# Split products in 64-column halves, the first normalisation on ScalarE, and another order of the turn

**Profiler page.** One profiled execution on the slowest core, in us unless ns is written; L12 is line 12 of the kernel. 1 busy time (PEld: TensorE's weight loads), 2 busy tenths in 40 slices (PEclk: granted clock), 3 DMA queues, 4 the chain that ended last, 5 costly groups with the idle time before them and its releaser, 6 DMA issues.

```text
span 4634.6 us, 177112 instructions
## 1 busy us (share of the span) xinstructions
PE 4480.7 (97%) x66308; PEld 3357.1 (72%) x66308; DVE 3677.7 (79%) x9894; ACT 3134.1 (68%) x5758; POOL 2078.8 (45%) x2190
## 2 busy tenths in 40 slices
PE   5999999999999999999999999999999999999998
PEld 3777777777777777777777777777777777777776
DVE  6878878887888788878887888788878887888785
ACT  3666666666666666666666666667666666676665
POOL 2444444444444444444444444444444444444444
PEclk9999999999999999999999999999999999999999
DMA  3433333333333333333333333333333333333332
GB/s 74 83 74 69 69 82 74 69 70 81 74 69 71 81 73 69 72 80 73 69 73 80 73 69 74 80 72 69 74 79 72 69 74 80 72 69 74 80 72 43
DMA packets 373104, 339.23 MB, mean 73 GB/s; under 512 B 191724, under 2 KB 372972, under 8 KB 373069
## 3 DMA queue, kind: packets, MB, share of 16 engines
q1 hardware_dynamic: 370168, 337.12, 34.7%
q10 hardware_dynamic: 2900, 1.61, 0.1%
HBM read 40.92 MB, written 19.27 MB: 13 GB/s over the span
## 4 chain that ended last, share of the span: by engine, by line
PE 42%; SPq 27%; DVE 17%; issue 8%; DMA 5%; DVEq 1%; ACT 0%; POOL 0%; POOLq 0%; ACTq 0%
SPq L292 14%; PE mm L371 14%; SPq L287 12%; PE ps_s L427 10%; PE ps_o L451 7%; PE mm L488 7%; DVE xhat L759 5%; DMA x_in<-in_x 4%; DVE that L759 2%; DVE prob L777 2%; PE ps_pt L436 2%; DVE st L750 2%; DVE rowsum L794 2%; PE mm L382 1%; DVE tT_low L856 1%
## 5 line engine op out<-in xcount | busy, mean ns | idle before, releaser
L672 ACT ACTIVATE hT<-mm,drop 128x392 f32<-128x392 f32 x1536 | 850.7, 587 | 425.6 <-PE mm L371 405.8
L488 PE MATMUL mm<-w2s,hT 128*64 128x96 f32 x24576 | 1124.2, 248 | 1.5 <-ACT hT L672 1.4
L488 PEld LDWEIGHTS mm<-w2s,hT 128*64 128x64 f32 x24576 | 1051.2, 137 | 86.8 <-issue 82.1
L1013 POOL TENSOR_TENSOR yb<-yb,b2s 128x384 f32<-128x384 f32 x512 | 586.4, 1145 | 1053.9 <-ACT yb L605 1053.7
L1021 POOL TENSOR_TENSOR yb<-yb,gate 128x384 f32<-128x384 f32 x512 | 535.5, 1046 | 581.8 <-DVE gate L890 551.7
L427 PE MATMUL ps_s<-kd,q 128*64 128x196 f32 x6144 | 617.2, 334 | 95.2 <-DMA kd<-k 77.4
L605 ACT ACTIVATE yb<-mm 128x384 f32<-128x384 f32 x512 | 251.0, 490 | 533.8 <-PE mm L488 533.8
L427 PEld LDWEIGHTS ps_s<-kd,q 128*64 128x64 f32 x6144 | 410.9, 135 | 238.6 <-issue 130.3
L371 PE MATMUL mm<-tT_high,w_high 97*128 97x392 f16 x1536 | 514.1, 335 | 3.7 <-ACT hT L672 1.7
L371 PE MATMUL mm<-tT_high,w_low 97*128 97x392 f16 x1536 | 505.1, 329 | 0.0
L371 PE MATMUL mm<-tT_low,w_high 97*128 97x392 f16 x1536 | 505.0, 329 | 0.0
(11 more groups left out here) (123 smaller groups left out, 7936.2 us busy)
## 6 DMA issues: line engine op xcount, KB each, us to landing
vd<-v SPq DMA_DIRECT2D x512, 384.0 KB, 6.1
kd<-k SPq DMA_DIRECT2D x512, 147.0 KB, 2.9
x_in<-in_x SPq DMA_DIRECT2D x384, 42.0 KB
xr<-in_x SPq DMA_DIRECT2D x384, 42.0 KB
out<-acc SPq DMA_DIRECT2D x384, 42.0 KB
x_in<-in_x SPq DMA_DIRECT2D x128, 21.0 KB
xr<-in_x SPq DMA_DIRECT2D x128, 21.0 KB
out<-acc SPq DMA_DIRECT2D x128, 21.0 KB
```

Source lines behind the costliest of these rows:

```text
L488: ins = nc.tensor.matmul(ps[lanes, t * C:(t + 1) * C], hT[:, e * EC + j, tokens], w2s[:, e * EC + j, :], start=(j == 0), stop=(j == EC - 1))
L672: nc.scalar.activation(hT[:, n, 0:T], mm[bank(f"up{n}")][:, 0:T], ACT.Gelu, scale=drop[:, 1:2]).then_inc(gelu_done, 1)
L1013: nc.gpsimd.tensor_tensor(yb[e][:, :, :], yb[e][:, :, :], b2s[:, e:e + 1, :].broadcast_to([LANES, TILES, C]), ALU.add).then_inc(biased_don ...
```

**Starting point.**

- median of 3 runs: 4646.16 us (4643.88 to 4649.11)
- profiled execution, its own time: 4636.5 us
- span of its trace: 4634.6 us
- granted TensorE clock: 0.999 of full
- PE busy with matmuls: 4480.7 us, 97% of the span, 66308 matmuls
- PE weight loads: 3357.1 us, 72%
- DVE: 3677.7 us, 79%
- ACT: 3134.1 us, 68%
- POOL: 2078.8 us, 45%
- xhat on DVE (L759): 372.0 us in 512 instructions

**Computes.**

```python
def reference(x, L0_conv_w_qkv, L0_conv_pos_emb, L0_conv_w_out, L0_conv_b_out, L0_ffn_gate_w, L0_ffn_gate_b,
              L0_ffn_w1, L0_ffn_b1, L0_ffn_w2, L0_ffn_b2):          # x: (16, 56, 56, 96) float32
    # _L0_conv_ref: shifted 7x7-window attention, 12 heads of 32, on the channel-normalised x
    x = jnp.roll(x, shift=(-DISP, -DISP), axis=(1, 2))
    q, k, v = jnp.split(x @ w_qkv.T, 3, axis=-1)                    # each cut into 64 windows of 49 tokens an image
    dots = jnp.einsum('bhwid,bhwjd->bhwij', q, k) * scale
    dots = dots + pos_emb[rel[:, :, 0], rel[:, :, 1]] + mask
    attn = jax.nn.softmax(dots, axis=-1)
    out = jnp.einsum('bhwij,bhwjd->bhwid', attn, v)                 # heads joined, windows put back
    out = jnp.roll(out @ w_out.T + b_out, shift=(DISP, DISP), axis=(1, 2))
...
    # _L0_ffn_ref: four experts of 96 -> 384 -> 96, each token keeps its two best
    probs = jax.nn.softmax(jnp.einsum('bsd,de->bse', x, gate_w) + gate_b, axis=-1)
    masked = probs * mask                                           # mask: the TOP_K = 2 largest
    masked = masked / (jnp.sum(masked, axis=-1, keepdims=True) + 1e-09)
    h = jax.nn.gelu(jnp.einsum('bsd,edh->ebsh', x, w1) + b1[:, None, None, :], approximate=False)
    y = jnp.einsum('ebsh,ehd->ebsd', h, w2) + b2[:, None, None, :]
    out = jnp.einsum('bse,ebsd->bsd', masked, y)
...
    x = x + _L0_conv_ref(_ln_c(x), ...)
    t = _to_tokens(x)
    t = t + _L0_ffn_ref(_ln_t(t), ...)
    return _from_tokens(t, x)
```

**Modification.**

`product` takes a number of parts. With two parts each of its three passes is issued as two matmuls of 64 columns, one for each half of the output partitions, and so has the form of the products that already work in halves. Nine of the eighteen query, key and up products of a turn are done so (up1, up2, up3, up5, up6, up10, up11, k0, q0). The order of PE's turn is another: work in halves stands next to other work in halves, so that PE goes from 128 columns to 64 or back 8 times a turn. The orders of the other engines and `RING` follow. The first normalisation moves from DVE to ACT, as `x * rs - mean * rs` with the second term made on POOL by two small operations. The arithmetic of the products is unchanged.

```diff
-RING = (("up8", 0), ("q0", 3), ("k1", 3), ("down1", 0), ("k2", 3), ("out", 1), ("up9", 0), ("down2", 0), ("q1", 3),
-        ("q2", 3), ("v0", 3), ("up10", 0), ("up11", 0), ("v1", 3), ("v2", 3), ("T2", 1), ("v3", 3), ("down3", 0),
-        ("up0", 1), ("up1", 1), ("up2", 1), ("T1", 4), ("gate", 1), ("down0", 1), ("up3", 1), ("up4", 1), ("up5",
-        1), ("up6", 1), ("k0", 4), ("up7", 1))
+RING = (("q2", 3), ("up4", 0), ("down0", 0), ("up5", 0), ("up6", 0), ("up7", 0), ("up8", 0), ("up9", 0), ("up10",
+        0), ("up11", 0), ("out", 1), ("down1", 0), ("v0", 3), ("down2", 0), ("v1", 3), ("v2", 3), ("v3", 3), ("T1",
+        4), ("T2", 1), ("down3", 0), ("k0", 4), ("gate", 1), ("k1", 4), ("k2", 4), ("up0", 1), ("up1", 1), ("q0",
+        4), ("up2", 1), ("up3", 1), ("q1", 4))
...
+                if valid(d + 4):
+                    load_x(d + 4)
                 if valid(d + 2):
                     value_blocks(d + 2)
                     load_residual(d + 2)
                 if valid(d + 4):
-                    load_x(d + 4)
-                if valid(d + 3):
-                    key_blocks(d + 3)
+                    key_blocks(d + 4)
...
-            def product(out, weights, inputs, start=True, stop=True):
-
+            def product(out, weights, inputs, parts):
+
+                width = 128 // parts
                 for n, (w, x) in enumerate(((0, 0), (0, 1), (1, 0))):
-                    ins = nc.tensor.matmul(out, weights(w), inputs(x), start=start and n == 0, stop=stop and n == 2)
+                    for part in range(parts):
+                        r = slice(width * part, width * part + width)
+                        ins = nc.tensor.matmul(out[r, :], weights(w)[:, r], inputs(x), start=n == 0, stop=n == 2)
                 return ins
...
-            def project(s, name, col):
+            def project(s, name, col, parts):
                 ps = take(s, name)
                 pe.wait_ge(xT_done, s + 1)
-                return product(ps[:, 0:T], lambda n: wqkv_hl[n][:, col:col + 128], lambda n: xT[n][:, 0:T])
+                return product(ps[:, 0:T], lambda n: wqkv_hl[n][:, col:col + 128], lambda n: xT[n][:, 0:T], parts)
...
-            def ffn_up(s, n):
+            def ffn_up(s, n, parts=1):
                 ps = take(s, f"up{n}")
                 if n == 0:
                     pe.wait_ge(tT_done, s + 1)
                 product(ps[:, 0:T], lambda h: w1_hl[h][:, n * 128:(n + 1) * 128],
-                        lambda h: tT[h][:, 0:T]).then_inc(up_filled, 1)
+                        lambda h: tT[h][:, 0:T], parts).then_inc(up_filled, 1)
...
             def turn(d):
+                if valid(d + 2):
+                    turn_probs(d + 2, 0)
+                if valid(d + 3):
+                    queries(d + 3, 2)
                 if valid(d):
+                    ffn_up(d, 4)
+                    ffn_down(d, 0)
+                    ffn_up(d, 5, 2)
+                    ffn_up(d, 6, 2)
+                if valid(d + 1):
+                    attend(d + 1, 3)
+                if valid(d + 2):
+                    turn_probs(d + 2, 1)
+                if valid(d):
+                    ffn_up(d, 7)
                     ffn_up(d, 8)
-                if valid(d + 1):
-                    attend(d + 1, 3)
-                if valid(d + 2):
-                    turn_probs(d + 2, 0)
-                if valid(d + 3):
-                    queries(d + 3, 0)
-                    keys(d + 3, 1)
+                    ffn_up(d, 9)
+                if valid(d + 3):
+                    scores(d + 3, 0)
+                if valid(d):
+                    ffn_up(d, 10, 2)
+                    ffn_up(d, 11, 2)
+                if valid(d + 1):
+                    out_project(d + 1)
                 if valid(d):
                     ffn_down(d, 1)
                 if valid(d + 3):
-                    keys(d + 3, 2)
-                if valid(d + 1):
-                    out_project(d + 1)
-                if valid(d):
-                    ffn_up(d, 9)
-                    ffn_down(d, 2)
-                if valid(d + 3):
-                    queries(d + 3, 1)
-                    queries(d + 3, 2)
-                if valid(d + 2):
-                    turn_probs(d + 2, 1)
-                if valid(d + 3):
                     values(d + 3, 0)
                 if valid(d):
-                    ffn_up(d, 10)
-                    ffn_up(d, 11)
+                    ffn_down(d, 2)
+                if valid(d + 3):
+                    values(d + 3, 1)
+                    scores(d + 3, 1)
+                    values(d + 3, 2)
+                    values(d + 3, 3)
                 if valid(d + 2):
                     attend(d + 2, 0)
+                if valid(d + 4):
+                    first_norm(d + 4)
+                if valid(d + 1):
+                    second_norm(d + 1)
+                if valid(d + 2):
                     turn_probs(d + 2, 2)
-                if valid(d + 3):
-                    values(d + 3, 1)
-                    values(d + 3, 2)
-                if valid(d + 1):
-                    second_norm(d + 1)
-                if valid(d + 3):
-                    scores(d + 3, 0)
-                    values(d + 3, 3)
                 if valid(d):
                     ffn_down(d, 3)
+                if valid(d + 4):
+                    keys(d + 4, 0, 2)
+                if valid(d + 1):
+                    gate_scores(d + 1)
+                if valid(d + 3):
+                    scores(d + 3, 2)
+                if valid(d + 4):
+                    keys(d + 4, 1)
+                    keys(d + 4, 2)
+                if valid(d + 2):
+                    turn_probs(d + 2, 3)
                 if valid(d + 1):
                     ffn_up(d + 1, 0)
-                if valid(d + 3):
-                    scores(d + 3, 1)
-                if valid(d + 1):
-                    ffn_up(d + 1, 1)
-                    ffn_up(d + 1, 2)
-                if valid(d + 4):
-                    first_norm(d + 4)
                 if valid(d + 2):
                     attend(d + 2, 1)
                 if valid(d + 1):
-                    gate_scores(d + 1)
-                    ffn_down(d + 1, 0)
-                if valid(d + 3):
-                    scores(d + 3, 2)
-                if valid(d + 1):
-                    ffn_up(d + 1, 3)
-                    ffn_up(d + 1, 4)
-                    ffn_up(d + 1, 5)
-                if valid(d + 2):
-                    turn_probs(d + 2, 3)
+                    ffn_up(d + 1, 1, 2)
+                if valid(d + 4):
+                    queries(d + 4, 0, 2)
+                if valid(d + 3):
+                    scores(d + 3, 3)
+                if valid(d + 1):
+                    ffn_up(d + 1, 2, 2)
+                    ffn_up(d + 1, 3, 2)
+                if valid(d + 2):
                     attend(d + 2, 2)
-                if valid(d + 1):
-                    ffn_up(d + 1, 6)
-                if valid(d + 4):
-                    keys(d + 4, 0)
-                if valid(d + 1):
-                    ffn_up(d + 1, 7)
-                if valid(d + 3):
-                    scores(d + 3, 3)
+                if valid(d + 4):
+                    queries(d + 4, 1)
...
+            def normalise(dst, src, rs, shift, ready, done, s):
+                act.wait_ge(ready, s + 1)
+                for t in range(TILES):
+                    ins = nc.scalar.activation(dst[:, t, :], src[:, t, :], ACT.Identity, bias=shift[:, t:t + 1],
+                                               scale=rs[:, t:t + 1])
+                ins.then_inc(done, 1)
+
+            def first_normalise(s):
+                if not first(s):
+                    act.wait_ge(T1_filled, s)
+                normalise(xhat, x_in, rs1, shift1, shifted1, xhat_done, s)
...
                 if valid(d + 2):
-                    exponentials(d + 2, 1)
-                if valid(d + 3):
-                    query_copy(d + 3, 0)
-                    key_copy(d + 3, 1)
-                if valid(d + 2):
                     exponentials(d + 2, 2)
+                    exponentials(d + 2, 3)
                 if valid(d):
                     down_copy(d, 1)
                 if valid(d + 3):
-                    key_copy(d + 3, 2)
-                if valid(d + 2):
-                    exponentials(d + 2, 3)
-                    probT_copy(d + 2, 0)
+                    values_copy(d + 3, 0)
+                if valid(d + 4):
+                    first_normalise(d + 4)
...
             def first_stats(s):
+                if not first(s):
+                    dve.wait_ge(xhat_done, s)
                 dve.wait_ge(x_loaded, (s + 1) * 4 * 16)
                 norm_stats(x_in, st1, mv1, stats1, mean1, s)
...
-            def first_normalise(s):
-                if not first(s):
-                    dve.wait_ge(T1_filled, s)
-                normalise(xhat, x_in, mv1, rs1, rstd1, xhat_done, s)
...
             def turn(d):
```

(170 more changed lines are left out.)

12 lines of the change are left out of this document (2 added, 10 removed).

**Forecast.** The prediction took TensorE, busy for 97%, to bound the kernel: 1.7 + 0.6 - 0.3 = 2.0 us a turn, 260 us over 130 turns, so 4646 becomes about 4385 us, range 4325 to 4480.

**After the run.** New time over old: 0.9383, so faster.

The changed kernel takes 4359.41 us, median of 4 runs (4356.63 to 4361.73), against 4645.57 us before. The ratio is 0.9383, with a 95% interval of 0.9367 to 0.9399. The forecast was 4385 us, with a range of 4325 to 4480.

What follows compares the result with a forecast made beforehand.

Steps and rivals of the forecast that it cites:

- the largest term: In PE's stream, 12 round trips between column modes become 4; eight fewer at 0.21 us save 1.7 us a turn.
- The price of one round trip: On PE, going into 64-column work costs about 0.09 us and going out about 0.12 us, together 0.21 us.
- TensorE bounds the kernel: TensorE is busy for 97% of the span, so any gain must come out of PE's own stream.
- The wait for the keys goes, because the keys are made sooner: Keys made before the turn that scores them remove PE's wait for their transfer, 0.6 us a turn.
- Splitting costs nothing: On PE, 27 added matmuls a turn count nothing: a pair of halves starts 0.16 us after the last, like whole passes.
- New waits, 0.3 us a turn: Waits in the new order, for a ring bank or the normalised x, were put at 0.3 us a turn.

**Why the time came out near the forecast, and what the forecast had wrong.**

The forecast was 4385 us and the kernel takes 4359. It had the largest term right, missed what set the old turn, and came so near because its errors offset one another.

**The main cause: PE changes column mode 8 times a turn instead of 24.** The forecast put eight round trips fewer at 0.21 us each, 1.7 us a turn. Making the changed kernel's nine split products whole again gives five of the eight back, and the kernel takes 4477.9 instead of 4359.4 us. That comparison is too small, because in the changed kernel something else holds PE up (see the new waits below). Measured against the variant in which nothing does (the changed kernel with x normalised on DVE, 4322.9 us, turn 33.01 us), the kernel with whole products takes 155 us more and its turn of 34.25 us is 1.24 us longer, 0.25 us for a round trip. The old order gave the same price once nothing else held it: with the loads of x issued early, six round trips were worth 1.52 us a turn, 191 us. It is the changes of mode and not the halves: with nine more products split where no change of mode goes with it, a pair of halves starts 0.165 us after the last one, where a whole pass starts 0.166 us after the last, and the kernel takes 4360.2 us. The other three round trips went by the order alone. From the old kernel with its loads first to the changed order with whole products, the turn falls from 34.74 to 34.25 us and the time by 50 us, and that holds whatever else the new order does. With these 0.49 us counted in full it is 1.73 us a turn and 205 us of the kernel's time; the five alone are 155 us, more than any other part of the change.

The price of one round trip, 0.21 us in the forecast, was 0.04 us too low. It had the 0.09 us gap on the way in, and 0.12 us for the way out from a down product of 2.13 us against one of 2.01 us. With neighbours in halves on both sides that product takes 1.98 us, with work in 128 columns ahead of it 2.03, and with such work on both sides 2.13. So a border costs the gap of 0.09 us, 0.05 us in the product behind it, and 0.10 us on the way out, and about 0.01 us more stands in the first pass after it, which takes 0.17 to 0.18 instead of 0.16 to 0.17 us. With the output projection, one feed-forward-up product and a down product the whole is 2.74 us against 2.48 us in halves. That the forecast's 1.7 us for the mode and the measured 1.73 us agree is luck: eight at 0.25 would have been 2.0 us, and the three that went by the order came with a gain of only 0.49 us.

The Trainium skill, TensorEngine Tiling (Array Packing), Key Properties, says that a change of the tiling mode, and not of the tile alone, drains TensorE. The traces agree: 0.26 instead of 0.16 to 0.17 us between the starts on either side of a border, and no such step between a pair of halves and the next.

**"TensorE bounds the kernel": this step failed.** PE was busy for 97% of the old span, but the old turn of 35.56 us was set by a loop. The attention of pair 3 released the value copies on SyncE's queue; the residual loads and the loads of x stood behind them in order; x then went through the statistics, the normalisations and the logits on DVE, which released the scores on PE, and these led to the attention again. PE's own stream needed 34.74 us. The chain of waits in the page of the old kernel pointed at it, with 42% of its time on PE and 27% in SyncE's queue, and the forecast did not use it. Two comparisons show it. Issuing the loads of x ahead of the value copies, with nothing else changed, took the old kernel from 4641.7 to 4528.2 us. And halves in the old order were worth 44 us with the loads behind and 191 us with the loads ahead (in the first case the granted clock also fell 14 times, about 17 us). The changed kernel issues x ahead of the value copies as well. With PE's old order kept, that small edit alone is worth 113 us, 0.82 us a turn, over a third of the whole gain.

**"The wait for the keys goes, because the keys are made sooner": right in the outcome, wrong in the reason.** The forecast counted 0.6 us. The wait was the place where PE stood while the loop closed, and the old kernel lost it without making a key sooner, when the loads of x moved. It lost 0.82 us, since part of PE's waiting was at the scores behind the logits and not at the keys (its weight loads waited there 38.2 us in the 78 turns from 1000 to 3800 us, and no longer once the loads had moved).

**Splitting costs nothing: right.** Twenty-seven more matmuls a turn, and 54 in the run with everything split, added nothing that can be measured. A whole 16-bit weight load took 96 to 99 ns and one of a half, of which there are twice as many, 109 to 112, and they stay hidden behind passes of 0.17 us. The Trainium skill, TensorEngine Tiling (Array Packing), Restrictions, states that column tiling switches Fast Weight Load off; the loads of 64 columns that are no shorter than those of 128 agree with it.

**New waits, 0.3 us a turn: right in size, though the forecast gave no working for it, and it is the price of one part of the change.** The four pieces of x on ACT stand between a value copy, which itself waits 1.60 us for a transfer, and the copy of the down product; the bank of that product is the one that the last values product needs, and it starts 0.22 us late. By then the chain of waits runs in a loop again, through the value transfers, this stretch of ACT and PE. With the normalisation back on DVE the kernel takes 4322.9 us, 37 less, and the turn is 0.23 us shorter. The relief of DVE that the move gave was not needed: DVE at 92% did not hold PE.

In turns: 0.82 (the loop) + 0.49 (three round trips and whatever else the order did) + 1.24 (five round trips) - 0.23 (x on ACT) = 2.32 us, and the turn fell from 35.56 to 33.24 us. The forecast had 0.6 + 1.7 - 0.3 = 2.0. In kernel times, in the same order, it is 113 + 50 + 155 - 37 = 281 of the 286 us.

What stays open is how the 0.49 us divides: the step from the old order to the new one changes the order of four engines at once, and the three round trips in it would make 0.75 at the price of the others. It was not taken apart.

**What to carry to other kernels.**

Going to 64 columns and back cost TensorE a quarter of a microsecond here, so small products of full width that stand alone between products in halves are best issued as halves, or moved together. Before counting on PE's stream, follow the chain of waits round one turn: if it goes through a queue and comes back to the same instruction one turn later, its length is the turn, and PE at 97% busy hides it. A load whose data is free early should stand in its queue ahead of transfers that wait for the turn's work, and a step moved to a less busy engine still has to fit in front of whatever that engine does next.

**What the runs showed of the hardware that was not expected.**

A DVE operation can take longer when it begins while GpSimd is at work. In the changed kernel the subtraction of the row maximum took 1.46 us at one place, where GpSimd had an addition under way (2314.42 to 2315.42), and 0.77 us at the other, where GpSimd was idle (DVE twice, then POOL; start us, length us):

```profile
2314.59 1.46 DVE L812 TENSOR_TENSOR prob<-prob,rowmax 128x588 f32<-128x588 f32 x1
2321.97 0.77 DVE L812 TENSOR_TENSOR prob<-prob,rowmax 128x588 f32<-128x588 f32 x1
```

```profile
2314.42 1.00 POOL L1036 TENSOR_TENSOR xb<-xr,bos 128x384 f32<-128x384 f32 x1
```

DVE's busy time rose from 3677.7 to 3712.8 us although 372.0 us of work on x had left it; among the operations that grew are this subtraction, from 776 to 1078 ns in the mean, and the pieces of the second normalisation, from 330 to 630 ns. Overlap alone does not do it. In the kernel before, the same subtraction began 0.14 us ahead of a GpSimd multiplication and took no longer than it does alone; there the multiplication took 1.32 us, where another took 0.83 us:

```profile
2308.78 0.77 DVE L786 TENSOR_TENSOR prob<-prob,rowmax 128x588 f32<-128x588 f32 x1
```

```profile
2308.92 1.32 POOL L1021 TENSOR_TENSOR yb<-yb,gate 128x384 f32<-128x384 f32 x1
```

So it looks as if the one that begins second waits. That is read from such overlaps; no run here tried it alone.

Waits of PE can come with a lower clock. In the old order with nine products in halves and the loads behind, PE waited twice in each turn, 1.3 us in all, and only there did the granted clock fall in mid-run, to 0.5 of full, 14 times. From 2356.0 to 2359.4 us it did so right behind these waits, and the scores in it took 2.07 us instead of 1.22. That the waits brought it about is not shown.
